# A fused layer on Trainium2: another order of loads and splits in the opening of its first stage

## The chip, the cores and the metric

One NeuronCore of a Trainium2 chip runs the kernel. The metric is device time in microseconds of one execution, over the whole kernel; the change touches only its first 60 us or so.

## What is computed

The input x has 8192 tokens (4 sequences of 2048) of 512 numbers, in float32. The reference, cut down:

```python
xn = layernorm(x)                                  # over the 512 numbers of a token
q, k, v = xn @ Wq, xn @ Wk, xn @ Wv                # 16 query heads, 4 key/value heads of 32
att = softmax(causal(q @ k.T) * 32**-0.5) @ v @ Wo
probs = softmax(masked(xn @ gate_w.T))             # 32 experts, 3 of 8 groups kept
# top 6 experts of a token, 96 slots for each expert, expert MLP of width 352
moe = sum over the 6 experts of weight * (silu(g) * u) @ w_down
shared = (silu(xn @ ws_g) * (xn @ ws_u)) @ ws_down # width 704, all tokens
out = x + att + moe + shared
```

## The kernel before, in words

The kernel has four stages: A (layernorm, projections, router and shared expert), M (experts), B (attention) and C (output projection). The change is in `stage_a`.

Stage A takes the tokens in 16 chunks of 512, each of four tiles of 128 tokens (NT = 4), with 512 features as four blocks of 128 (KC = 4). For a chunk VectorE (DVE in the profile) takes statistics of x (L535), their variance (L541, L544), an inverse deviation with ScalarE's square root (ACT, L433) and scales x into `xn` (L565). TensorE (PE) transposes xn block by block (L743); ScalarE copies each block rounded into `x_hi` (L451) and VectorE takes the rest as `x_lo` (L571). Weights are split the same way: ScalarE makes `w_hi` (L441, in `whi`), VectorE `w_lo` (L583, in `wlo`). A product of stage A is then 12 matmuls, hi by hi, lo by hi and hi by lo for each of four blocks (L752).

In a chunk TensorE runs these products in order: the gate (L775 to L778), V, four of Q, K, then eleven of the shared expert, each into one of three banks `acc`, which come free when the earlier product has been taken out. Behind V it waits for ScalarE's copy of the gate's product, `l_f` (L459), to transpose it (L796). The products of Q and K are taken out by ScalarE (`qk_hi`, L456) and VectorE (`qk_lo`, L597, five per chunk); the first shared-expert product needs the third qk_lo, the second the fourth, the third the fifth. After the shared expert come the down products (L836), whose results VectorE adds to `y_sb` (L723).

The weights come in 26 pieces, each staged in one of eight buffers: pieces 0 to 3 are K and V (256 columns), 4 to 7 Q (512 columns), 8 to 19 the shared expert's gate and up weights, 20 to 25 its down weights (KC = 4, NEAR = 8, LATE = 20, NPC = 26). A piece's load waits until VectorE has split the piece that held its buffer.

Each engine executes its own list in order and waits on semaphores; that list is written out by hand. In the opening before the change:

- SyncE (SP): loads of ident, upper, cst and the router weights g_f (L328 to L331, 64 to 66 KB each), x of chunk 0 in one load of 1 MB (L332), a wait for VectorE's seven initial operations, two stores of zeros from xn (L334, L335), the 26 pieces (L339), the fill of the table `tab` (L340, 8 bytes per packet), the store of xn (L342), x of chunk 1 (L343), and then the loop over chunks.
- ScalarE: deviation, the router weights' split, pieces 0 to 7, the four x_hi, pieces 8 to 19, a wait until VectorE has split 20 pieces, and then the body of chunk 0, which takes pieces 20 to 25 in pairs.
- VectorE: constants, statistics to scaling of chunk 0, the router weights' rest, pieces 0 to 7, the four x_lo, pieces 8 to 19, and the body of chunk 0. In that body the statistics of chunk 1, which wait for its x, stand between the second and the third qk_lo.
- TensorE: waits for the constants and all four scaled tiles, transposes, and goes on to the products.

The order on VectorE in the body of chunk 0:

```python
low(1)
if nxt:
    ln_stats(c + 1)
    ln_variance(c + 1)
if begin:
    wlo(range(LATE + 2, LATE + 4))
low(2)
```

Of the kernel before, what the change touches and what calls it, by code (L numbers as in the profile page):

```python
# [30 lines left out]
T = B * S  # L31
NH, NKV, HD = 16, 4, 32
GROUP = NH // NKV
KC = D // P
CH = 512
NT = CH // P
# [5 lines left out]
E, TOPK, NG, TG, CAP, I = 32, 6, 8, 3, 96, 352  # L42
# [108 lines left out]
def stage_a(nc, t, car):  # L151

    ctx = ExitStack()
    with ctx:
# [6 lines left out]
        def sem(name):  # L161
            return ctx.enter_context(nc.semaphore(name))


        w_hi, w_lo, x_hi, x_lo, x_sb, xn, y_sb, ident, v_f, v_t, sil, h_sb = (
            car[n] for n in ("w_hi", "w_lo", "x_hi", "x_lo", "x_sb", "xn", "y_sb", "ident", "v_f", "v_t", "sil", "h_sb"))
        d_hi = sb("d_hi", [P, FM, D], F32R)
        d_lo = sb("d_lo", [P, FM, D], F32R)
        g_f = sb("g_f", [P, KC, E])
        gw = sb("gw", [P, KC, 2 * E], F32R)  # L170
        uppf = sb("uppf", [P, P])
        before = sb("before", [P, P], BF16)
        ones = sb("ones", [P, P], BF16)
        cst = sb("cst", [P, 2 * E + NG * NG + NT])
# [50 lines left out]
        cst_in = sem("cst_in")  # L225
        w_in = [sem(f"w_in{n}") for n in range(2 * NT)]
        g_in = sem("g_in")
# [3 lines left out]
        w_lo_done = sem("w_lo_done")  # L231
        init_v = sem("init_v")
        x_in = sem("x_in")
        xr_in = sem("xr_in")
        xn_out = sem("xn_out")
        qkv_out = sem("qkv_out")
# [2 lines left out]
        tab_init = sem("tab_init")  # L239
# [17 lines left out]
        ln_done = sem("ln_done")  # L257
# [25 lines left out]
        NEAR = 2 * KC  # L283
# [11 lines left out]
        LATE = NPC - FM  # L295
        place = [n % NST for n in range(LATE)] + [0, 1, 2, 3, 5, 6]

        def staged(n):
            return stg[place[n]][:, 0:pieces[n][3]]

        def earlier(n):

            return [m for m in range(n) if place[m] == place[n]]
# [6 lines left out]
        x_d = t["x"].rearrange("(c t p) d -> c p t d", p=P, t=NT)  # L310
# [4 lines left out]
        def chunk(ap, c):  # L315
            return ap[c] if isinstance(c, int) else ap[ds(c, 1)].rearrange("o p t d -> (o p) t d")
# [8 lines left out]

        @block.sync
        def _(sp):
            sp.dma_start(ident[:], t["ident"]).then_inc(cst_in, 16)  # L328
            sp.dma_start(uppf[:], t["upper"]).then_inc(cst_in, 16)
            sp.dma_start(cst[:], t["cst"]).then_inc(cst_in, 16)  # L330
            sp.dma_start(g_f[:], t["w_g"]).then_inc(g_in, 16)  # L331
            sp.dma_start(x_sb[:], chunk(x_d, 0)).then_inc(x_in, 16)  # L332
            sp.wait_ge(init_v, 7)
            sp.dma_start(t["xn"][T:T + CAP, :], xn[0:CAP, 0, :]).then_inc(tab_init, 16)  # L334
            sp.dma_start(t["base"][T:T + CAP, :], xn[0:CAP, 0, :]).then_inc(tab_init, 16)  # L335
            for n, (src, hi, lo, cols) in enumerate(pieces):
                if earlier(n):
                    sp.wait_ge(w_lo_done, earlier(n)[-1] + 1)
                sp.dma_start(staged(n), src).then_inc(w_in[place[n]], 16)  # L339
            sp.dma_start(t["tab"].rearrange("(e s) w -> s e w", s=CAP), empty[:]).then_inc(tab_init, 16)  # L340
            sp.wait_ge(ln_done, NT)
            sp.dma_start(chunk(xn_d, 0), xn[:]).then_inc(xn_out, 16)  # L342
            sp.dma_start(x_sb[:], chunk(x_d, 1)).then_inc(x_in, 16)  # L343

            def body(c, nxt, nxt2):
                sp.wait_ge(ysb_done, c * NT + 2)
                sp.sem_inc(sp_pass, 1)
                sp.dma_start(y_sb[:], chunk(x_d, c)).then_inc(xr_in, 16)
                if not nxt:
                    sp.wait_ge(xn_out, 16 * NC)  # L350
                    sp.wait_ge(xt_done, NC * KC)
                    load_weights(sp, t, 0, car["wgu0"], car["wdn0"], car["w_in"][0])
                sp.wait_ge(qlo_done, c * (NKV + 1) + NKV + 1)
                sp.sem_inc(sp_pass, 1)
                sp.wait_ge(qhi_done, c * (NKV + 1) + NKV + 1)
                sp.sem_inc(sp_pass, 1)
                sp.dma_start(columns(t["q_hi"], c), qk_hi[:, 0:NKV, :].bitcast(F32)).then_inc(qkv_out, 16)
                sp.dma_start(columns(t["q_lo"], c), qk_lo[:, 0:NKV, :].bitcast(F32)).then_inc(qkv_out, 16)
                sp.dma_start(columns(t["k_hi"], c), qk_hi[:, NKV:NKV + 1, :].bitcast(F32)).then_inc(qkv_out, 16)
                sp.dma_start(columns(t["k_lo"], c), qk_lo[:, NKV:NKV + 1, :].bitcast(F32)).then_inc(qkv_out, 16)  # L360
                sp.wait_ge(vt_done, c + 1)
                sp.sem_inc(sp_pass, 1)
                sp.dma_start(chunk(v_d, c), v_t[:]).then_inc(qkv_out, 16)
                if nxt:
                    sp.wait_ge(ln_done, c * NT + 2 * NT)
                    sp.sem_inc(sp_pass, 1)
                    sp.dma_start(chunk(xn_d, c + 1), xn[:]).then_inc(xn_out, 16)
                if nxt2:
                    sp.dma_start(x_sb[:], chunk(x_d, c + 2)).then_inc(x_in, 16)
                if not nxt:  # L370
                    sp.wait_ge(acc_done, NC * NACC)
                    for part in range(JC):
                        load_qk(sp, t, car, 0, 0, part)
                sp.wait_ge(ysb_done, c * NT + NT + 2)
                sp.sem_inc(sp_pass, 1)
                sp.dma_start(chunk(base_d, c), y_sb[:]).then_inc(y_out, 16)
                if nxt:
                    sp.wait_ge(y_out, c * 16 + 16)
                    sp.sem_inc(sp_pass, 1)

            sp.wait_ge(w_lo_done, NPC)
            with sp.Fori(0, NC - 2) as c:
                body(c, True, True)
            body(NC - 2, True, False)
            body(NC - 1, False, False)
            sp.wait_ge(tab_init, 48)
            sp.wait_ge(xn_out, 16 * NC)
            sp.wait_ge(qkv_out, 80 * NC)
# [41 lines left out]
        def _(act):  # L430
            def deviation(c):
                act.wait_ge(var_done, 2 * c + 2)
                nc.scalar.activation(dev[:], var[:], ACT.Sqrt).then_inc(dev_done, 1)  # L433

            deviation(0)

            def whi(ns):

                for n in ns:
                    act.wait_ge(w_in[place[n]], 16 * (len(earlier(n)) + 1))  # L440
                    nc.scalar.activation(pieces[n][1], staged(n), ACT.Copy).then_inc(w_hi_done, 1)  # L441

            act.wait_ge(g_in, 16)
            nc.scalar.activation(gw[:, :, 0:E], g_f[:], ACT.Copy).then_inc(g_hi_done, 1)
            whi(range(NEAR))

            def xhi(c):

                for k in range(KC):
                    act.wait_ge(xt_done, c * KC + k + 1)  # L450
                    nc.scalar.activation(x_hi[:, k, :], xtp[:, k % 2, :], ACT.Copy).then_inc(xhi_done, 1)  # L451

# [40 lines left out]
                    xhi(c + 1)  # L493

            act.wait_ge(init_v, 1)
            xhi(0)
            whi(range(NEAR, LATE))
            act.wait_ge(w_lo_done, LATE)
            body(0, True, True)
# [7 lines left out]
        def _(dve):  # L507
# [21 lines left out]
                            ALU.add).then_inc(init_v, 1)  # L529
            dve.wait_ge(init_v, 7)  # L530

            def ln_stats(c):
                dve.wait_ge(x_in, c * 16 + 16)
                for i in range(NT):
                    V.bn_stats(out=stats[:, i, :], in_=x_sb[:, i, :]).then_inc(x_free, 1)  # L535

            def ln_variance(c):
# [30 lines left out]
            def xlo(c, ks=range(KC)):  # L568
                for k in ks:
                    dve.wait_ge(xhi_done, c * KC + k + 1)  # L570
                    V.tensor_tensor(x_lo[:, k, :], xtp[:, k % 2, :], x_hi[:, k, :].bitcast(F32),  # L571
                                    ALU.subtract).then_inc(xlo_done, 1)


            ln_stats(0)
            ln_variance(0)
            ln_inverse(0)
            ln_scale(0)
            def wlo(ns):

                for n in ns:
                    dve.wait_ge(w_hi_done, n + 1)
                    V.tensor_tensor(pieces[n][2], staged(n), pieces[n][1].bitcast(F32),  # L583
                                    ALU.subtract).then_inc(w_lo_done, 1)

            dve.wait_ge(g_hi_done, 1)
            V.tensor_tensor(gw[:, :, E:2 * E], g_f[:], gw[:, :, 0:E].bitcast(F32), ALU.subtract).then_inc(g_lo_done, 1)
            wlo(range(NEAR))
            xlo(0)
            wlo(range(NEAR, LATE))  # L590

            def body(c, nxt, begin=False):
                count[0] = 0
# [139 lines left out]
        def _(pe):  # L733
            M = nc.tensor.matmul

            def transposes(c, ks=range(KC)):

                pe.wait_ge(ln_done, c * NT + NT)
                for k in ks:
                    if not isinstance(c, int) or c * KC + k >= 2:  # L740
                        pe.wait_ge(xlo_done, c * KC + k - 1)
                    for i in range(NT):
                        last = nc.tensor.transpose(xtp[:, k % 2, i * P:(i + 1) * P],  # L743
                                                   xn[:, i, k * P:(k + 1) * P], ident[:])
                    last.then_inc(xt_done, 1)
# [93 lines left out]
                    last.then_inc(y_done, 1)  # L839

            pe.wait_ge(cst_in, 48)
            transposes(0)
            pe.wait_ge(init_v, 7)
            with pe.Fori(0, NC - 1) as c:
                body(c, True)
# [1075 lines left out]
```

## Time and profile before

| | before |
|---|---|
| median of 3 runs | 3511.58 us (3509.11 to 3514.94) |
| the profiled execution's own time | 3526.04 us |
| span of its profile | 3524.3 us |
| mean granted clock of TensorE | 0.994 |
| TensorE busy | 3451.1 us |
| VectorE busy | 2166.8 us |
| ScalarE busy | 1605.0 us |

Times in the profile are in us from the start of the span. A row of a timeline gives start, duration, engine, line, operation, what it writes and reads, and how many instructions were merged; in brackets stands how long the engine had been idle and what released it. A row of windows gives, for a stretch, each engine's busy time, the granted clock of TensorE (1.00 is 2.4 GHz, 0.50 is 1.2 GHz), the mean busy share of the DMA engines and the rate.

### The profile page before, as it was taken

The page shows a single profiled execution, that of the slowest core. Times are in us where ns is not written, and L with a number is a line of the kernel's source. Part 1 is how long each engine was busy: PE and PEld are TensorE (multiplying, and loading weights), DVE is VectorE, ACT ScalarE, POOL GpSimd, SP SyncE. Part 2 cuts the span into 40 slices and gives each one's busy share as a digit, 9 for nine tenths or more (in the row PEclk, how much of TensorE's full clock was granted, in tenths as well). Part 3 has the DMA queues.
Part 4 walks back from the last instruction along what each step waited for, and adds up shares of the span by engine and source line. Part 5 has one row for each costly group of instructions (what it writes and reads, how often), then busy time and mean ns, then how long its engine had stood idle before and what let it go on. Part 6 is the DMA issues. An engine that isn't in the chain of part 4 may idle for free. (4 is left out here: it accounts for less than half of the span.)

```text
span 3524.3 us, 57377 instructions
## 1 busy us (share of the span) xinstructions
PE 3451.1 (98%) x19864; PEld 2227.0 (63%) x19864; DVE 2166.8 (61%) x5314; ACT 1605.0 (46%) x3331; POOL 2068.9 (59%) x1598
## 2 busy tenths in 40 slices
PE   7999999999997999999999999999999999999999
PEld 5788787877876555555555555555555555555487
DVE  6455454545543333677777777777777777777444
ACT  3232222223221111566666666666666666666611
POOL 0332432333244232688878978797889789878800
PEclk9999999999998999999999999999999999999999
DMA  6223233323325998322022212212320222030187
GB/s 181 93 98 119 93 104 113 104 93 101 121 75 145 318 307 270 68 68 62 23 68 65 52 36 68 65 34 57 68 62 25 69 65 64 23 81 28 31 306 246
DMA packets 265834, 358.70 MB, mean 102 GB/s; under 512 B 95452, under 2 KB 105308, under 8 KB 265624
## 3 DMA queue, kind: packets, MB, share of 16 engines
q1 hardware_dynamic: 235912, 326.38, 31.1%
q0 software_dynamic: 17920, 12.82, 1.8%
q10 hardware_dynamic: 11792, 16.82, 1.3%
q8 instruction: 117, 1.92, 0.2%
q14 instruction: 93, 0.76, 0.1%
HBM read 234.18 MB, written 121.38 MB: 101 GB/s over the span
## 5 line engine op out<-in xcount | busy, mean ns | idle before, releaser
L1528 ACT ACTIVATE prb<-banks 128x512 f32<-128x512 f32 (+3 forms) x2560 | 1158.6, 560 | 638.0 <-PE banks L1625 632.6
L1552 DVE TENSOR_REDUCE mx<-banks 128x1 f32<-128x512 f32 x1496 | 957.6, 681 | 333.6 <-PE banks L1610 333.6
L397 POOL DMA_INDIRECT tab_s<-pay,slot x384 | 377.5, 983 | 745.0 <-DVE tokf L695 480.0
L1470 POOL TENSOR_TENSOR rows<-rows,prb 128x1024 f32<-128x1024 f32 x252 | 595.8, 2389 | 0.0
L1555 DVE CUSTOM_DVE_ANT_0 banks<-banks,bias 128x384 f32<-128x384 f32 x981 | 498.7, 525 | 116.1 <-PE banks L1610 114.9
L1637 PE MATMUL ops<-prb,vst 128*32 128x512 f32 (+3 forms) x5120 | 557.2, 534 | 3.2 <-POOL prb L1451 3.2
L1625 PE MATMUL banks<-w_hi,x_hi 97*128 97x512 f32 (+2 forms) x1280 | 494.8, 397 | 2.3 <-DVE ones_b L1545 1.7
L1625 PE MATMUL banks<-w_lo,x_lo 97*128 97x512 f32 (+2 forms) x1280 | 484.5, 396 | 1.2 <-ACT prb L1528 0.5
L1610 PE MATMUL banks<-x_lo,w_lo 96*128 96x512 f32 (+2 forms) x1280 | 463.6, 375 | 0.0
L1610 PE MATMUL banks<-x_hi,w_hi 96*128 96x512 f32 (+2 forms) x1197 | 436.9, 377 | 0.0
L752 PE MATMUL acc<-x_hi,w_hi 128*128 128x512 f32 x1088 | 430.5, 396 | 6.3 <-DVE qk_lo L597 6.3
L752 PE MATMUL acc<-x_hi,w_lo 128*128 128x512 f32 x1088 | 425.3, 391 | 0.0
L752 PE MATMUL acc<-x_lo,w_hi 128*128 128x512 f32 x1088 | 425.0, 391 | 0.0
L1625 PEld LDWEIGHTS banks<-w_hi,x_hi 97*128 97x128 f32 x1280 | 242.0, 189 | 212.5 <-issue 123.2
L1625 PEld LDWEIGHTS banks<-w_lo,x_lo 97*128 97x128 f32 x1280 | 239.3, 188 | 212.7 <-issue 116.1
L1464 POOL TENSOR_TENSOR rows<-prb 128x1024 f32<-128x1024 f32 x128 | 303.7, 2394 | 100.7 <-ACT prb L1528 100.7
L1451 POOL TENSOR_SCALAR_AFFINE_SELECT prb<-prb 128x256 f32<-128x256 f32 x512 | 199.6, 408 | 204.2 <-ACT prb L1528 200.7
L1470 POOL TENSOR_TENSOR third_sum<-third_sum,prb 128x1024 f32<-128x1024 f32 x126 | 301.2, 2390 | 0.0
L1637 PEld LDWEIGHTS ops<-prb,vst 128*32 128x32 f32 x5120 | 133.6, 109 | 253.6 <-ACT prb L1528 129.6
L1610 PEld LDWEIGHTS banks<-x_lo,w_lo 96*128 96x128 f32 x1280 | 242.5, 190 | 42.1 <-DVE mx L1552 20.3
L1610 PEld LDWEIGHTS banks<-x_hi,w_hi 96*128 96x128 f32 x1197 | 228.0, 191 | 40.5 <-DVE mx L1552 19.7
L752 PEld LDWEIGHTS acc<-x_hi,w_hi 128*128 128x128 f32 x1088 | 205.4, 189 | 50.4 <-DVE qk_lo L597 7.0
(174 smaller groups left out, 4205.5 us busy)
## 6 DMA issues: line engine op xcount, KB each, us to landing
wgu<-in_e_gu SPq DMA_DIRECT2D x24, 1408.0 KB
rows<-in_x SPq DMA_DIRECT2D x16, 1024.0 KB
xn_s<-rows SPq DMA_DIRECT2D x16, 1024.0 KB, 5.1
y_sb<-in_x SPq DMA_DIRECT2D x16, 1024.0 KB
q_hi_s<-qk_hi SPq DMA_DIRECT2D x16, 1024.0 KB
q_lo_s<-qk_lo SPq DMA_DIRECT2D x16, 1024.0 KB
base<-y_sb SPq DMA_DIRECT2D x16, 1024.0 KB
w_hi<-q_hi_s SPq DMA_DIRECT2D x64, 256.0 KB, 8.2
```

Of the source, the lines that this page charges most:

```text
L397: nc.gpsimd.indirect_dma_start(t["tab"], bass.IndirectOffsetOnAxis(ap=slot[:, i, k:k + 1], axis=0), pay[:, i, k, :], None, bounds_check=E ...
L752: last = M(acc[0:width, i % ACCB, :], w[:, k, col:col + width], x[:, k, :], start=(n == 0), stop=(n == 3 * KC - 1))
L1451: nc.gpsimd.affine_select(out=blk, in_=blk, compare_op=ALU.is_ge, fill=0.0, base=0, pattern=[[0, 2], [1, P]], channel_multiplier=-1).then_ ...
L1464: nc.gpsimd.tensor_tensor(acc4, prb[:, slot(bg, f, pr)], prb[:, slot(bg, f + 1, pr)], ALU.add).then_inc(add_done, 1)
L1470: nc.gpsimd.tensor_tensor(acc4, acc4, prb[:, slot(bg, n, pr)], ALU.add).then_inc(add_done, 1)
L1528: nc.scalar.activation(prb[:, slot(bg, k, h // 2), h % 2, q0:CH], bank("score", bg, GROUP * k + h)[:, q0:CH], ACT.Exp, scale=SCALE).then_i ...
L1552: V.tensor_reduce(mx[:, h * NKT + qt, j:j + 1], held[:, 0:wr], AX.X, ALU.max).then_inc(mred_done, 1)
L1555: V.tensor_tensor_reduce(held[:, 0:wr], held[:, 0:wr], bias[:, CH - wr:CH], 1.0, LOWEST, ALU.add, ALU.max, mx[:, h * NKT + qt, j:j + 1]).t ...
L1610: M(bank("piece", bg, n)[:, 0:w], qst[p][0:R3, qt // NT, h, qt % NT * P:(qt % NT + 1) * P], kst[p][0:R3, k0:k0 + w], start=True, stop=True ...
L1625: M(bank("score", bg, u)[:, q0:CH], kst[p][0:R3 + 1, kt * P:(kt + 1) * P], qst[p][0:R3 + 1, j, h, q0:CH], start=True, stop=True).then_inc( ...
L1637: last = M(ops[HD * h:HD * (h + 1), q0:CH], vst[p][:, kt, :], prb[:, slot(bg, k, h // 2), h % 2, q0:CH], start=(kt == 0), stop=(r == 3), s ...
```

## The change

In the opening, SyncE loads x of chunk 0 first, in four loads of one tile with a semaphore each. The constants, the router weights and the two stores of zeros are issued by ScalarE, which for the stores waits only for VectorE's four fills. VectorE takes statistics tile by tile as they land, and TensorE's first block of transposes starts on each tile when it is scaled. ScalarE splits pieces 0 to 3, then x blocks 0 and 1, pieces 4 to 7, and x blocks 2 and 3; VectorE takes x blocks 0 and 1, pieces 0 to 3, x blocks 2 and 3, and then all others. SyncE loads x of chunk 1 ahead of piece 20, after the scaling of chunk 0, where it was loaded after the store of xn.

```diff
 SyncE
-            sp.dma_start(ident[:], t["ident"]).then_inc(cst_in, 16)
-            sp.dma_start(uppf[:], t["upper"]).then_inc(cst_in, 16)
-            sp.dma_start(cst[:], t["cst"]).then_inc(cst_in, 16)
-            sp.dma_start(g_f[:], t["w_g"]).then_inc(g_in, 16)
-            sp.dma_start(x_sb[:], chunk(x_d, 0)).then_inc(x_in, 16)
-            sp.wait_ge(init_v, 7)
-            sp.dma_start(t["xn"][T:T + CAP, :], xn[0:CAP, 0, :]).then_inc(tab_init, 16)
-            sp.dma_start(t["base"][T:T + CAP, :], xn[0:CAP, 0, :]).then_inc(tab_init, 16)
+            for i in range(NT):
+                sp.dma_start(x_sb[:, i, :], x_d[0][:, i, :]).then_inc(x_first[i], 16)
             for n, (src, hi, lo, cols) in enumerate(pieces):
+                if n == LATE:
+                    sp.wait_ge(ln_done, NT)
+                    sp.dma_start(x_sb[:], chunk(x_d, 1)).then_inc(x_in, 16)
                 if earlier(n):
                     sp.wait_ge(w_lo_done, earlier(n)[-1] + 1)
                 sp.dma_start(staged(n), src).then_inc(w_in[place[n]], 16)
             sp.dma_start(t["tab"].rearrange("(e s) w -> s e w", s=CAP), empty[:]).then_inc(tab_init, 16)
-            sp.wait_ge(ln_done, NT)
             sp.dma_start(chunk(xn_d, 0), xn[:]).then_inc(xn_out, 16)
-            sp.dma_start(x_sb[:], chunk(x_d, 1)).then_inc(x_in, 16)
 ScalarE
+            act.dma_start(cst[:], t["cst"]).then_inc(cst_in, 16)
+            act.dma_start(uppf[:], t["upper"]).then_inc(cst_in, 16)
+            act.dma_start(ident[:], t["ident"]).then_inc(cst_in, 16)
+            act.dma_start(g_f[:], t["w_g"]).then_inc(g_in, 16)
+            act.wait_ge(init_v, 4)
+            act.dma_start(t["xn"][T:T + CAP, :], xn[0:CAP, 0, :]).then_inc(tab_init, 16)
+            act.dma_start(t["base"][T:T + CAP, :], xn[0:CAP, 0, :]).then_inc(tab_init, 16)
             deviation(0)
...
-            whi(range(NEAR))
+            whi(range(KC))
...
             act.wait_ge(init_v, 1)
-            xhi(0)
+            xhi(0, (0, 1))
+            whi(range(KC, NEAR))
+            xhi(0, (2, 3))
             whi(range(NEAR, LATE))
 VectorE
-            def ln_stats(c):
-                dve.wait_ge(x_in, c * 16 + 16)
+            def ln_stats(c, begin=False):
+                if not begin:
+                    dve.wait_ge(x_in, c * 16)
                 for i in range(NT):
+                    if begin:
+                        dve.wait_ge(x_first[i], 16)
                     V.bn_stats(out=stats[:, i, :], in_=x_sb[:, i, :]).then_inc(x_free, 1)
...
-            ln_stats(0)
+            ln_stats(0, True)
...
-            wlo(range(NEAR))
-            xlo(0)
-            wlo(range(NEAR, LATE))
+            xlo(0, (0, 1))
+            wlo(range(KC))
+            xlo(0, (2, 3))
+            wlo(range(KC, LATE))
 TensorE
-            def transposes(c, ks=range(KC)):
-                pe.wait_ge(ln_done, c * NT + NT)
+            def transposes(c, ks=range(KC), begin=False):
+                if not begin:
+                    pe.wait_ge(ln_done, c * NT + NT)
...
                     for i in range(NT):
+                        if begin and k == 0:
+                            pe.wait_ge(ln_done, i + 1)
...
-            transposes(0)
+            transposes(0, begin=True)
```

## Rows read from the trace of the kernel before

**Rows 1.** The page, engines' busy time and share of the span

```profile
PE 3451.1 (98%) x19864; PEld 2227.0 (63%) x19864; DVE 2166.8 (61%) x5314; ACT 1605.0 (46%) x3331; POOL 2068.9 (59%) x1598
```

**Rows 2.** What TensorE waited for, whole span: us in total, times, longest

```profile
PE xtp L743 <- DVE rows L565: 15.6, 1, 15.6
PE yp L836 <- DVE y_sb L723: 11.9, 7, 2.4
PE acc L752 <- DVE qk_lo L597: 6.3, 1, 6.3
```

**Rows 3.** Timeline of SyncE, 0 to 54 us (issues)

```profile
0.83 0.39 SPq L328 DMA_DIRECT2D ident<-in_ident  x1
...
2.68 0.43 SPq L332 DMA_DIRECT2D rows<-in_x  x1
...
31.89 4.36 SPq L342 DMA_DIRECT2D xn_s<-rows  x1
36.29 0.51 SPq L343 DMA_DIRECT2D rows<-in_x  x1
```

**Rows 4.** Timeline of VectorE, 8 to 32 us

```profile
9.02 2.47 DVE L535 BATCH_NORM_STATS2 stats<-rows 128x6 f32<-128x512 f32 x4 [4.78 <-DMA rows<-in_x]
...
13.50 1.92 DVE L565 TENSOR_SCALAR rows<-rows,mv,rstd 128x512 f32<-128x512 f32 x4
...
15.53 1.43 DVE L583 TENSOR_TENSOR w_lo<-y_sb,w_hi 128x256 fp32r<-128x256 f32 x4
...
21.81 0.69 DVE L571 TENSOR_TENSOR x_lo<-xtp,x_hi 128x512 fp32r<-128x512 f32 x1 [1.24 <-ACT x_hi L451]
...
28.09 1.96 DVE L583 TENSOR_TENSOR w_lo<-y_sb,w_hi 128x384 fp32r<-128x384 f32 x4
```

**Rows 5.** Timeline of all engines, 0 to 40 us: gate, l_f, first Q

```profile
23.61 0.66 PE L776 MATMUL acc<-x_hi,gw 128*64 128x512 f32 x1 [1.61 <-DVE x_lo L571]
...
30.08 0.59 ACT L459 ACTIVATE l_f<-acc 64x512 f32<-64x512 f32 x1 [0.81 <-DVE w_lo L583]
...
31.28 0.50 PE L752 MATMUL acc<-x_hi,w_hi 128*128 128x512 f32 x1
```

**Rows 6.** Timeline of VectorE, 33 to 61 us

```profile
37.95 0.68 DVE L597 TENSOR_TENSOR qk_lo<-acc,qk_hi 128x512 fp32r<-128x512 f32 x1
46.90 2.47 DVE L535 BATCH_NORM_STATS2 stats<-rows 128x6 f32<-128x512 f32 x4 [8.27 <-DMA rows<-in_x]
...
51.22 0.69 DVE L597 TENSOR_TENSOR qk_lo<-acc,qk_hi 128x512 fp32r<-128x512 f32 x1
...
55.39 0.69 DVE L597 TENSOR_TENSOR qk_lo<-acc,qk_hi 128x512 fp32r<-128x512 f32 x1
...
58.69 0.68 DVE L597 TENSOR_TENSOR qk_lo<-acc,qk_hi 128x512 fp32r<-128x512 f32 x1
```

**Rows 7.** Timeline of TensorE, 15 to 60 us: restart, third shared-expert product

```profile
51.96 0.79 PE L752 MATMUL acc<-x_hi,w_hi 128*128 128x512 f32 x1 [6.31 <-DVE qk_lo L597]
...
59.42 0.50 PE L752 MATMUL acc<-x_hi,w_hi 128*128 128x512 f32 x1
```

**Rows 8.** Windows: length, busy PE, PEld, DVE, ACT, POOL, then clock, DMA share, GB/s

```profile
5.00:9.00 4.00, 0.00 (x0) 0.00 (x0) 0.00 (x0) 0.00 (x0) 0.00 (x0) 1.00 1.04 348
...
52.00:56.00 4.00, 4.00 (x10) 3.13 (x11) 3.61 (x19) 0.00 (x0) 0.00 (x0) 0.51 0.27 70
...
573.00:578.00 5.00, 2.65 (x12) 1.85 (x11) 2.12 (x4) 1.08 (x2) 0.97 (x1) 1.00 0.01 0
```

**Rows 9.** DMA issues, 0 to 60 us: count, KB each, us from issue to landing

```profile
base<-rows SPq DMA_DIRECT2D x1, 192.0 KB, 5.2
...
ident<-in_ident SPq DMA_DIRECT2D x1, 64.0 KB, 1.9
...
tab_s<-empty SPq DMA_DIRECT2D x1, 24.0 KB, 10.9
```

**Rows 10.** Timeline of VectorE, 157 to 169 us: second addition to y_sb, second chunk

```profile
166.50 0.69 DVE L723 TENSOR_TENSOR y_sb<-yp,y_sb 128x512 f32<-128x512 f32 x1 [8.58 <-PE yp L836]
```

More of the change, by code:

```diff
@@ L233, in stage_a @@
         x_in = sem("x_in")
+        x_first = [sem(f"x_first{i}") for i in range(NT)]
         xr_in = sem("xr_in")
@@ L444, in _, with xhi @@
             nc.scalar.activation(gw[:, :, 0:E], g_f[:], ACT.Copy).then_inc(g_hi_done, 1)
-            whi(range(NEAR))
-            def xhi(c):
-                for k in range(KC):
+            whi(range(KC))
+            def xhi(c, ks=range(KC)):
+                for k in ks:
                     act.wait_ge(xt_done, c * KC + k + 1)
```

## Prediction

> **What bounds the kernel now.** I read the page's engine totals first [rows 1]: TensorE is busy for 3451.1 of 3524.3 us, so only its idle time, some 73 us, can be won, and a change of one opening can touch no more than its own share of that. The list of what TensorE waited for [rows 2] says where that idle time lies. Two of its entries are in this opening: 15.6 us before its first transpose, until VectorE has normalized x, and one wait of 6.31 us for VectorE's split of a product (qk_lo). A third, 11.9 us in seven waits for y_sb, recurs in the later chunks, which the diff leaves alone. What counts is thus when TensorE gets through the first chunk; from 59.42 on it runs without a gap until well into the second.
>
> The opening, in order of time. SyncE issues the four small loads at 0.83 to 2.64 and x only at 2.68 [rows 3]. VectorE begins its statistics at 9.02, when all of x is there, ends the scaling of x at 15.42 (13.50 + 1.92), and then splits weights and x almost without a pause to 30.05 (28.09 + 1.96) [rows 4]. ScalarE may empty the first product (l_f) only after the twentieth weight split: it starts at 30.08. TensorE, which began the gate product at 23.61 at half clock, starts the first Q product at 31.28, right after l_f [rows 5]. So VectorE's chain, and not TensorE, sets the date of Q; I count from there (Q = 31.28).
>
> The hole. VectorE ends the second qk_lo at 38.63 and then stands 8.27 us for the second chunk's x, at 46.90. The third qk_lo comes 5.01 us after that arrival (51.22 + 0.69), the fourth 9.18, the fifth 12.47 [rows 6]. TensorE runs dry at 45.65, restarts at 51.96 and begins the third shared-expert product at 59.42 [rows 7]. The x it waited for was issued at 36.29, behind an xn store whose issue alone took 4.36 us [rows 3], itself behind the small-packet fill of tab, 10.9 us to landing [rows 9].
>
> **The change part by part.**
>
> x first, by tile: the four tiles take the four issue slots from 0.83 on, so the last is issued at 2.64 and not 3.11. Bounds for the last tile's landing: late, 2.64 + 5.91 (now from the end of x's issue to 9.02) = 8.55; early, 0.83 + 1.9, a first landing as ident's [rows 9], plus 1 MB at 348 GB/s [rows 8] = 2.7 + 3.0 = 5.7. I take 7.0, about the middle: the issue is earlier and the 384 KB of zero stores stand beside x for less of its time, but the small loads now share the engines with it. The Trainium skill's page DMA: Bandwidth & Descriptors (section Issuing engines are not separate DMA queues) speaks against more: loads issued from several engines run on the same 16 DMA engines and interleave, so a second queue saves only issue time. By that rule the late bound, 8.55, would be the landing; it is a rival below.
>
> By tile, three of the four statistics run under the transfer: the last starts at 7.1 where it now starts at about 10.8 (9.02 + three steps of 0.6) [rows 4]. Everything to the end of the scaling follows at the same distance, so that goes from 15.42 to 11.7: 3.75 us earlier. Covers: the small loads keep their issue slots, on ScalarE, idle until the deviation anyway; if their sharing holds the constants back by 1 to 2 us, VectorE's three small initial operations start at 5 to 6, and the price is up to 0.8 us. The second store of zeros is now issued on ScalarE's sixth slot, at about 3.1; with the 5.2 us of today's [rows 9] it lands by 8.3, ahead of the scaling at 9.8. ScalarE's first table load moves behind its issues, to 3.6 to 4.9; free, as the deviation comes at 8.5.
>
> x split ahead of most weights: the same instructions in another order on ScalarE and VectorE, about 13.1 us of work on VectorE. Now it waits 1.4 us in them, mostly 1.24 before the third x_lo [rows 4]. In the new order the first x_lo has no weight splits in front, so it waits for a transpose and ScalarE's split (1.1), and the third stands behind four weight splits of ScalarE (0.6): I take 2.0 in all, 0.5 worse; bounds 0 and 2.3 (three waits of 1.24 instead of one). Staging buffers come free 3 us later relative to the scaling, so the next weights are issued at about 14.9 and on; I reckon their landings end 0 to 1 us ahead of their use, and a late one is inside these bounds. TensorE's gate starts at about 18, its V product ends at about 25, and then it stands 2.5 us for l_f, which no longer hides in the product. That wait costs nothing while the clock holds: the rows show the granted clock at 1.00 over a wait of 2.4 us later on, and at 0.51 after the 6.31 us one [rows 8].
>
> So l_f, and Q with it, come 3.75 - 0.5 = 3.25 us earlier: Q at 28.0.
>
> Second x ahead of the down weights: it goes to SyncE behind the twentieth weight load, at about 23; its wait for the scaling is long satisfied, and what is queued behind it (six down-weight loads, the tab fill, the xn store) has slack: ScalarE takes the first of them only after its copy of the first Q product. Landing: at the price of today's 10.6 us (36.29 to 46.90) [rows 3, 6] at 33.6, without the tab traffic at about 29; VectorE gets there at Q + 7.35 = 35.4. The 8.27 us wait goes to zero either way. What is late next: the third qk_lo at Q + 7.35 + 5.01 = Q + 12.36, needed at Q + 14.37 (2.0 spare); the fourth at Q + 16.5, needed one product later at Q + 17.1 (0.6 spare); the fifth at Q + 19.8, needed at Q + 19.85 (level). So TensorE starts the third shared-expert product at Q + 19.9 where it now starts at Q + 28.14: 8.25 us, the 6.31 us wait and the nine matmuls at the half clock (1.2 GHz instead of 2.4) behind it, 1.8 us [rows 7, 8].
>
> Sum: 3.25 + 8.25 = 11.5 us. The later stages follow TensorE, so it should stay. The profiled execution took 3526.04 us (span 3524.3), and would take 3514.5; it lies 14.5 us above the median of the three runs, 3511.58, for which I forecast 3500.1.
>
> **The rivals.**
>
> Same transfers, no sooner: x lands at 8.55 by the shared engines. The last statistics then start at 8.6, 2.2 us earlier than now, the opening gives 1.7 and the whole 10.0: 3501.6. For it: x took 5.9 us from its issue. Chance 0.16.
>
> The clock falls in TensorE's new 2.5 us wait before l_f: the first nine Q matmuls cost 1.8 us more, 3501.9. Against it the 2.4 us wait that left it alone [rows 8]; for it, the Trainium skill (TensorE: Matmul & The Clock Gate, Part 1) says the point of the change varies from run to run. Chance 0.10.
>
> Only half of the second part: the fourth and fifth qk_lo have 0.6 and 0 us to spare, so a slip of VectorE's chain by 3 to 5 us, as when a down-weight load lands late, reopens the wait elsewhere: 4 to 6.5 us gained, 3505 to 3507.5. Chance 0.13. The change does nothing in the end (the start comes earlier and the later stages give it back): 3511.6. Chance 0.05.
>
> Slower: the recurrent wait for y_sb. In one chunk the second addition comes at 166.50, 8.58 us after VectorE was ready, and TensorE loses up to 2.4 us [rows 2, 10]; seven chunks have it. If the new rhythm brought it to fifteen at 2.4 us each, 36 - 11.9 = 24 us would be lost: 3524.2. It decides from eight more such waits on. Against it: no instruction of the loop changes its order. Chance 0.05.
>
> **How the numbers follow.** Forecast 0.51. The range reaches from 3496.5 (x at 5.7 and no more waits on VectorE than now: 13.3 us, and a little for the scatter of the runs, 3509.11 to 3514.94) to 3506.5, which takes in the first two rivals and most of the third. A measurement of this kernel tells about 0.2%, 7 us, from no change. Faster by more needs 3504.5: the forecast, the first two rivals and a little of the third, less some for scatter, 0.77. Same 0.18, slower 0.05.
>
> **What would show it.** Right: statistics in four single steps from about 4.5 to 7.8; scaling at about 9.8; the gate at about 18 at half clock; a wait of 2 to 3 us for l_f; Q at about 28; no wait of VectorE for x, none of TensorE over 1 us between Q and the second chunk; the third shared-expert product at about 48. Wrong: x's last tile after 8.6, a weight split of ScalarE waiting for its load, a qk_lo wait over 3 us, or more y_sb waits than seven.

## The result and the profile after

| | before | after |
|---|---|---|
| median of 20 runs each, taken side by side | 3512.80 us | 3505.89 us |
| lowest to highest | 3507.83 to 3516.99 | 3501.81 to 3510.22 |
| profiled execution (its span) | 3526.04 (3524.3) | 3508.64 (3506.7) |

The ratio is 0.9981, with a 95% interval of 0.9975 to 0.9987: the change gains 6.9 us (4.6 to 8.8) where I forecast 11.5. The median lies inside the range, 0.6 us from its upper end, 3506.5. The gain is clear of zero, but just short of the 0.2% (7.0 us) that I had set as the bound between faster and the same; by that bound it is the same, to which I gave 0.18. One of the 28 executions of before that stand beside the first four experiments below took 9945 us, and their ratios leave it out.

The two profiled executions differ by 17.4 us, and that must not be read as the gain. These are two rows of TensorE's waits in the profile after, whole span (us in total, times, longest):

```profile
PE xtp L755 <- DVE rows L573: 13.0, 1, 13.0
PE smp L808 <- ACT l_f L462: 5.6, 1, 5.6
```

The wait for qk_lo of [rows 2] is gone, a wait of 5.6 us for l_f is new, and the seven waits for y_sb, 11.9 us, are not in the list any more. No part of the diff touches those. The first gate matmul of the second and of the sixteenth chunk shows how much they are. TensorE's timeline of before:

```profile
102.14 0.39 PE L776 MATMUL acc<-x_hi,gw 128*64 128x512 f32 x1
...
1058.10 0.39 PE L776 MATMUL acc<-x_hi,gw 128*64 128x512 f32 x1
```

and of after:

```profile
98.13 0.39 PE L788 MATMUL acc<-x_hi,gw 128*64 128x512 f32 x1
...
1040.24 0.39 PE L788 MATMUL acc<-x_hi,gw 128*64 128x512 f32 x1
```

The second chunk starts 4.0 us earlier, the sixteenth 17.9. So 4.0 us came out of the opening that was changed, and 13.9 us out of the fourteen chunks between, whose code is the same. From the one to the other it is 956.0 us in the profile of before, 942.1 in that of after, and 941.7 to 942.1 in the nine profiles of the experiments below. Those 13.9 are most of the 14.5 us by which the profiled execution of before lay above its median. Below, a kernel whose second chunk starts no earlier than before's (the opening alone) has no y_sb wait in its profile and the median of before. The waits thus belong to that one execution of before, and the opening is what there is to explain.

In the opening the timeline of VectorE after, 0 to 56 us (start, length, engine, line, operation; in brackets the idle time before and who ended it), shows the constants late and the statistics in one run:

```profile
7.42 0.23 DVE L530 CAST before<-uppf 128x128 bf16<-128x128 f32 x1 [5.68 <-DMA ident<-in_ident]
...
7.83 2.47 DVE L543 BATCH_NORM_STATS2 stats<-rows 128x6 f32<-128x512 f32 x4
...
12.32 1.92 DVE L573 TENSOR_SCALAR rows<-rows,mv,rstd 128x512 f32<-128x512 f32 x4
...
15.50 1.48 DVE L579 TENSOR_TENSOR x_lo<-xtp,x_hi 128x512 fp32r<-128x512 f32 x2 [1.06 <-ACT x_hi L454]
...
27.75 0.69 DVE L591 TENSOR_TENSOR w_lo<-four,w_hi 128x512 fp32r<-128x512 f32 x1 [0.61 <-ACT w_hi L444]
...
31.31 0.56 DVE L591 TENSOR_TENSOR w_lo<-y_sb,w_hi 128x384 fp32r<-128x384 f32 x1 [1.00 <-ACT w_hi L444]
...
42.92 2.46 DVE L543 BATCH_NORM_STATS2 stats<-rows 128x6 f32<-128x512 f32 x4
```

The scaling is 1.2 us earlier than in [rows 4], not 3.75. From its end to the end of the weight splits VectorE needs 17.6 us (14.24 to 31.87), where it needed 14.6 (15.42 to 30.05). The second chunk's statistics (42.92) wait for nothing, where they stood 8.27 us [rows 6]. The DMA issues of after, 0 to 20 us (KB each, us to landing), give the reason for the late constants: 5.6 us for ident, against 1.9 in [rows 9].

```profile
cst<-in_cst ACTq DMA_DIRECT2D x1, 66.0 KB, 3.4
uppf<-in_upper ACTq DMA_DIRECT2D x1, 64.0 KB, 3.7
ident<-in_ident ACTq DMA_DIRECT2D x1, 64.0 KB, 5.6
```

The reason for the longer splits stands on ScalarE. What it waited for in the first 35 us: five and three weight loads, 5.0 us, where before it waited for one, 0.6 us.

```profile
ACT w_hi L444 <- DMA y_sb<-in_w_a: 3.5, 5, 1.1
ACT w_hi L444 <- DMA four<-in_w_a: 1.5, 3, 0.7
```

In TensorE's timeline after, 0 to 60 us, the l_f wait is 5.58 us, and the first Q matmul behind it takes 0.79 us instead of 0.50 [rows 5]:

```profile
20.42 0.66 PE L788 MATMUL acc<-x_hi,gw 128*64 128x512 f32 x1 [2.21 <-DVE x_lo L579]
...
32.73 0.66 PE L808 MATMUL smp<-ident,l_f 64*128 64x64 f32 x4 [5.58 <-ACT l_f L462]
33.32 0.79 PE L764 MATMUL acc<-x_hi,w_hi 128*128 128x512 f32 x1
...
55.42 0.50 PE L764 MATMUL acc<-x_hi,w_hi 128*128 128x512 f32 x1
```

The windows of after (columns as in [rows 8]) have the clock at 1.00 in the first part of TensorE's wait and at 0.50, the 1.2 GHz level, already before the wait ends at 32.73. Once TensorE goes on there are 11 matmuls in 4 us.

```profile
27.50:31.00 3.50, 0.00 (x0) 0.00 (x0) 2.19 (x4) 1.89 (x5) 0.00 (x0) 1.00 0.97 319
32.00:32.50 0.50, 0.00 (x0) 0.00 (x0) 0.00 (x0) 0.50 (x2) 0.00 (x0) 0.50 1.01 361
34.00:38.00 4.00, 4.00 (x11) 3.13 (x10) 2.21 (x6) 0.00 (x0) 0.00 (x0) 0.50 0.96 189
```

The account of the profile, to the third shared-expert product: scaling 1.2 us earlier, splits 3.0 longer, so l_f at 31.90, 1.8 later; Q at 33.32, 2.0 later. From Q to the third product 22.1 us, where 19.9 was forecast at full clock: 2.2 lost to the clock. The hole that is closed gives 8.25. The sum is 8.25 - 2.0 - 2.2 = 4.0 us, which is 59.42 [rows 7] to 55.42.

### The profile page after: what moved, and what is told of

It is laid out like the page before. It is cut to its first block and busy times, and to the rows that moved or that the text cites. A ratio compares the mean times of both kernels' runs of the same rounds, so it can differ in the third digit from the quotient of the medians.

```text
span 3506.7 us, 57380 instructions
## 1 busy us (share of the span) xinstructions
PE 3451.1 (98%) x19864; PEld 2228.1 (64%) x19864; DVE 2168.5 (62%) x5314; ACT 1605.6 (46%) x3331; POOL 2069.0 (59%) x1598
```

## The experiments

My theory: the second x is worth its whole 8.25 us, and the new opening costs 2 to 4 us instead of giving 3.25, for two reasons, constants that share the DMA engines with x and staging buffers that come free too late. Ratios are against the kernel before, run on the same chip.

| kernel | third product at | median us (runs) | ratio, 95% |
|---|---|---|---|
| before, beside the first four and beside the next four | 59.42 | 3512.31 (28), 3512.47 (18) | 1 |
| second x alone | 51.14 | 3503.62 (10) | 0.9976, 0.9967 to 0.9986 |
| opening alone | 59.51 | 3513.03 (11) | 1.0002, 0.9993 to 1.0011 |
| constants behind the scaling | 54.10 | 3504.99 (11) | 0.9979, 0.997 to 0.9988 |
| old order of the splits | 49.78 | 3503.28 (7) | 0.9973, 0.9962 to 0.9984 |
| old order, constants behind the scaling | 49.47 | 3502.77 (6) | 0.997, 0.9958 to 0.9982 |
| l_f copied early | 49.26 | 3503.95 (7) | 0.9972, 0.9961 to 0.9983 |
| all three | 48.00 | 3501.23 (5) | 0.9964, 0.995 to 0.9978 |
| the changed kernel again | 53.13 | 3506.20 (10) | 0.9983, 0.9974 to 0.9992 |
| x held for the constants | 54.94 | 3508.76 (1; before 3509.20) | |

**Second x alone**, put into the kernel before:

```diff
 for n, (src, hi, lo, cols) in enumerate(pieces):
+    if n == LATE:
+        sp.wait_ge(ln_done, NT)
+        sp.dma_start(x_sb[:], chunk(x_d, 1)).then_inc(x_in, 16)
...
-sp.wait_ge(ln_done, NT)
 sp.dma_start(chunk(xn_d, 0), xn[:]).then_inc(xn_out, 16)
-sp.dma_start(x_sb[:], chunk(x_d, 1)).then_inc(x_in, 16)
```

> Only the second chunk's x is moved ahead of the down weights; the opening is that of before. Theory A (the second x is worth all of its 8.25 us, and the changed opening gave back about 4.3 of it): the first Q product stays at 31.3, VectorE has no wait for x, TensorE none for the third qk_lo, and the third shared-expert product starts at 51.2 instead of 59.42: 8.2 us gained. Rival B (the second x is worth only the 4.0 us seen, the opening is neutral): it starts at 55.4.

VectorE's timeline has the statistics at once behind the second qk_lo, and the third qk_lo at 42.94, 8.3 us earlier than in [rows 6]; the fifth, at 50.41, is 8.3 us earlier too:

```profile
38.63 2.46 DVE L536 BATCH_NORM_STATS2 stats<-rows 128x6 f32<-128x512 f32 x4
...
42.94 0.68 DVE L598 TENSOR_TENSOR qk_lo<-acc,qk_hi 128x512 fp32r<-128x512 f32 x1
...
50.41 0.68 DVE L598 TENSOR_TENSOR qk_lo<-acc,qk_hi 128x512 fp32r<-128x512 f32 x1
```

TensorE's timeline has Q at 31.32 and the third product 19.8 us behind it, the 19.9 of the forecast; 59.42 - 51.14 is 8.3 us, and the median falls by 8.7.

```profile
51.14 0.50 PE L753 MATMUL acc<-x_hi,w_hi 128*128 128x512 f32 x1
```

So this part alone gains as much as the whole change or more; the rest of it costs.

**Opening alone**: the changed kernel with the second x back behind the xn store.

```diff
-    if n == LATE:
-        sp.wait_ge(ln_done, NT)
-        sp.dma_start(x_sb[:], chunk(x_d, 1)).then_inc(x_in, 16)
...
+sp.wait_ge(ln_done, NT)
 sp.dma_start(chunk(xn_d, 0), xn[:]).then_inc(xn_out, 16)
+sp.dma_start(x_sb[:], chunk(x_d, 1)).then_inc(x_in, 16)
```

> All of the change but the second x, which is loaded after the xn store as before. Theory A: l_f at 31.9, Q at 33.3 and at half clock as in the changed kernel; x of the second chunk lands about 1 us later than the 46.9 of before, so that VectorE's wait for it absorbs the loss, and the third shared-expert product starts at 60 to 61, 0.5 to 1.5 us later than before: no measurable difference. The prediction's own sum (opening 3.25 us earlier): Q at 28.0. Rival B: Q at 31.3.

No gain, and no y_sb wait in the profile. TensorE waits for l_f and falls to half clock, and the second x comes late as before, so that TensorE waits a second time, 3.17 us, again with half clock behind it (0.80 us for the first matmul):

```profile
30.54 0.66 PE L807 MATMUL smp<-ident,l_f 64*128 64x64 f32 x4 [4.50 <-ACT l_f L461]
...
51.20 0.80 PE L763 MATMUL acc<-x_hi,w_hi 128*128 128x512 f32 x1 [3.17 <-DVE qk_lo L605]
...
59.51 0.39 PE L763 MATMUL acc<-x_hi,w_hi 128*128 128x512 f32 x1
```

In this kernel l_f was 0.4 us earlier than before (29.70), yet the third product was not: the hole takes up whatever the opening does, since the second x sets the date. I had expected l_f at 31.9 and Q at 33.3 as in the changed kernel; both came 2.2 us sooner (Q at 31.12), which is why the changed kernel is profiled again below.

**Constants behind the scaling**: VectorE waits for the three small loads, and does its three initial operations, only after ln_scale(0).

```diff
-dve.wait_ge(cst_in, 48)
-V.tensor_copy(before[:], uppf[:]).then_inc(init_v, 1)
...
-dve.wait_ge(init_v, 7)
...
 ln_scale(0)
+dve.wait_ge(cst_in, 48)
+V.tensor_copy(before[:], uppf[:]).then_inc(init_v, 1)
...
+dve.wait_ge(init_v, 7)
```

> The changed kernel, with VectorE's wait for the constants and its three small initial operations moved behind the scaling of x. If the constants' landing (7.4) is what holds the statistics: they start at 4.1 on the first tile, the last at 8.1, the scaling at about 10.8 instead of 12.3, and the whole chain follows: l_f at 30.3 instead of 31.9, the third shared-expert product at about 53.8 instead of 55.4. If the weights' loads have a date of their own behind x, the scaling moves but l_f stays at 31.9.

VectorE's timeline now has the single statistics of the forecast, from the first tile on:

```profile
3.96 0.69 DVE L536 BATCH_NORM_STATS2 stats<-rows 128x6 f32<-128x512 f32 x1 [2.23 <-DMA rows<-in_x]
...
8.13 0.69 DVE L536 BATCH_NORM_STATS2 stats<-rows 128x6 f32<-128x512 f32 x1 [1.24 <-DMA rows<-in_x]
...
10.83 1.92 DVE L566 TENSOR_SCALAR rows<-rows,mv,rstd 128x512 f32<-128x512 f32 x4
```

So the constants did hold the statistics. The last tile of x lands at about 8.1, between my 7.0 and the late bound of 8.55, and the scaling comes 2.7 us earlier than before. Yet l_f comes 0.4 us later than before, for ScalarE's timeline shows the last weights late:

```profile
29.37 0.52 ACT L444 ACTIVATE w_hi<-y_sb 128x384 fp32r<-128x384 f32 x1 [1.70 <-DMA y_sb<-in_w_a]
...
30.52 0.59 ACT L462 ACTIVATE l_f<-acc 64x512 f32<-64x512 f32 x1 [0.62 <-DVE w_lo L591]
```

Against the changed kernel's first profile, l_f comes 1.4 us earlier, nearly all of the 1.5 by which the scaling does. Against its second profile (below) it is 0.1 of 1.2, and the third product, 54.10, lies between those of the two. The median is 0.9 us under that of the changed kernel, within the scatter. What the late constants cost at the third product is thus not settled by this kernel.

**Old order of the splits**, with all else as changed:

```diff
 ScalarE
-whi(range(KC))
+whi(range(NEAR))
...
-xhi(0, (0, 1))
-whi(range(KC, NEAR))
-xhi(0, (2, 3))
+xhi(0)
 VectorE
-xlo(0, (0, 1))
-wlo(range(KC))
-xlo(0, (2, 3))
-wlo(range(KC, LATE))
+wlo(range(NEAR))
+xlo(0)
+wlo(range(NEAR, LATE))
```

> The changed kernel with the splits of weights and x in the order of before. If the order is what lost the opening (staging buffers free 2.4 us later, so later loads, so waits of ScalarE and VectorE for weights): the first buffer is free at 14.9, the waits for weights go, l_f starts 14.65 after the end of the scaling (14.2), at 28.9, the V product ends at about 29.5 so that TensorE hardly waits and the clock holds, Q starts at 30.1 and the third shared-expert product at 50.0: 9.4 us gained on the kernel before. If the loads themselves are slower beside the rest, l_f stays above 31.

The first weight load that must wait for a buffer is issued at 15.98 in SyncE's timeline of before, at 17.34 in that of after:

```profile
17.34 1.76 SPq L337 DMA_DIRECT2D y_sb<-in_w_a  x4
```

and at 14.00 here:

```profile
14.00 1.75 SPq L337 DMA_DIRECT2D y_sb<-in_w_a  x4
```

ScalarE copies l_f at 28.76, 3.1 us before the changed kernel, and TensorE's timeline has a wait of 0.96 us, Q at once at full clock, and the third product 5.6 us earlier than in the changed kernel's first profile (3.4 us earlier than in the second, below):

```profile
29.59 0.43 PE L805 MATMUL smp<-ident,l_f 64*128 64x64 f32 x4 [0.96 <-ACT l_f L462]
29.95 0.50 PE L761 MATMUL acc<-x_hi,w_hi 128*128 128x512 f32 x1
...
49.78 0.50 PE L761 MATMUL acc<-x_hi,w_hi 128*128 128x512 f32 x1
```

A window of it behind the l_f wait:

```profile
30.00:34.00 4.00, 4.00 (x19) 3.27 (x19) 2.94 (x8) 0.90 (x2) 0.00 (x0) 1.00 1.06 333
```

19 matmuls in 4 us against 11. Not all of the 3.1 us at l_f is the order: in this profile the constants landed sooner and the scaling starts at 11.53, 0.8 us before the changed kernel's. From the end of the scaling to l_f it takes 15.3 us, against 17.7 and 16.7 in the two profiles of the changed kernel; the half clock behind l_f, which is absent here, makes most of the rest. The medians differ by 2.6 us. So the reordering of the splits turned the opening's gain into a loss. But that gain is small: the second x alone has its third product at 51.14, only 1.4 us later than here.

**Old order and constants behind the scaling**, both edits above:

> The changed kernel with the splits in the order of before and VectorE's constants behind the scaling. If the two repairs add: statistics start at 4, the scaling at about 10.8, l_f 14.65 us after its end plus the 0.4 for the constants (28.0), the third shared-expert product at about 49: 10.5 us gained on the kernel before. If the weights' loads set a date of their own: l_f stays at the 28.8 of the order alone, 9.5 us.

The third product at 49.47 is only 0.3 us before that of the old order alone, and the medians do not tell the two apart. With the buffers in the old order the constants are worth next to nothing.

**l_f copied early**: in the changed kernel, new order and all, ScalarE's copy of l_f moves from behind the twentieth weight split to behind the fourteenth.

```diff
-act.wait_ge(acc_done, c * NACC + 1)
-nc.scalar.activation(l_f[:], acc[0:2 * E, 0, :], ACT.Copy).then_inc(l_done, 1)
+if not begin:
+    act.wait_ge(acc_done, c * NACC + 1)
+    nc.scalar.activation(l_f[:], acc[0:2 * E, 0, :], ACT.Copy).then_inc(l_done, 1)
...
-whi(range(NEAR, LATE))
+whi(range(NEAR, NEAR + 6))
+act.wait_ge(acc_done, 1)
+nc.scalar.activation(l_f[:], acc[0:2 * E, 0, :], ACT.Copy).then_inc(l_done, 1)
+whi(range(NEAR + 6, LATE))
```

> The changed kernel, with ScalarE's copy of the gate's product (l_f) moved from behind all twenty weight splits to behind the fourteenth. If TensorE's wait for l_f and the half clock behind it are what the late splits cost: no wait over 1 us for l_f, the first two Q products run at full clock while the last weights are split, VectorE goes on at once with the router when its splits are done, and the third shared-expert product starts at about 50.7 instead of 55.4, bound then by VectorE's chain of qk_lo: some 4.7 us gained on the changed kernel. If VectorE's weight waits alone set the date, it stays at 54 to 55.

TensorE's timeline: the wait for l_f is 0.29 us, and the chain of VectorE's qk_lo now sets the date, with waits of 0.38, 1.14 and 0.27 us, 1.8 in all.

```profile
26.69 0.44 PE L812 MATMUL smp<-ident,l_f 64*128 64x64 f32 x4 [0.29 <-ACT l_f L505]
...
41.81 0.50 PE L768 MATMUL acc<-x_hi,w_hi 128*128 128x512 f32 x1 [0.38 <-DVE qk_lo L610]
...
45.98 0.50 PE L768 MATMUL acc<-x_hi,w_hi 128*128 128x512 f32 x1 [1.14 <-DVE qk_lo L610]
...
49.26 0.50 PE L768 MATMUL acc<-x_hi,w_hi 128*128 128x512 f32 x1 [0.27 <-DVE qk_lo L610]
```

So the weights that land late cost TensorE at most these 1.8 us by themselves; what costs more is that l_f stands behind them in ScalarE's order.

**All three**: old order, constants behind the scaling, l_f early.

> Old order of the splits, constants behind the scaling, and l_f early, with x by tile and the second x ahead. VectorE's chain is then the bound: its splits end at about 27.7, the router follows at once, and the third shared-expert product starts at about 47 to 48: 11.5 to 12.5 us gained on the kernel before. If TensorE is the bound instead, l_f early adds nothing to the 49 of the other two repairs.

```profile
48.00 0.50 PE L765 MATMUL acc<-x_hi,w_hi 128*128 128x512 f32 x1 [0.27 <-DVE qk_lo L607]
```

That row of TensorE's timeline is 11.4 us earlier than before, and the median 11.2 us lower. This kernel has the earliest third product and the lowest median here, 4.7 us under that of the changed kernel; with five runs its interval overlaps those of the other kernels that gain.

**The changed kernel again**, to see how far the opening differs between executions:

> The changed kernel once more, nothing altered, to see how far its opening varies between executions: the copy with the second x at its old place had the same opening up to l_f and showed it at 29.7 instead of 31.9, with the constants at 6.8 instead of 7.4. If that is ordinary scatter of the loads, this look shows l_f between 29.5 and 32 and the third shared-expert product between 53 and 55.5; if the late second x made the difference, l_f stays at 31.9.

TensorE's timeline of this profile:

```profile
31.49 0.66 PE L808 MATMUL smp<-ident,l_f 64*128 64x64 f32 x4 [4.50 <-ACT l_f L462]
32.08 0.79 PE L764 MATMUL acc<-x_hi,w_hi 128*128 128x512 f32 x1
...
53.13 0.50 PE L764 MATMUL acc<-x_hi,w_hi 128*128 128x512 f32 x1
```

The same kernel has the third product at 53.13 and not at 55.42: l_f comes at 30.66, 1.2 us earlier, and the half clock costs 1.2 us (53.13 - 32.08 - 19.9) instead of 2.2. The clock falls both times. Over two profiles the change gives 4.0 and 6.3 us up to here, and the medians show 6.9 and 6.3.

**x held for the constants**: SyncE issues x only when the small loads have landed.

```diff
 SyncE
+sp.wait_ge(cst_in, 48)
 for i in range(NT):
     sp.dma_start(x_sb[:, i, :], x_d[0][:, i, :]).then_inc(x_first[i], 16)
```

> The changed kernel, with SyncE's first loads of x held back until the three constants have landed, so that these three loads from ScalarE's queue run with no x beside them. If sharing the DMA engines with x made the constants late (5.6 us from issue to landing of ident, where it took 1.9 on SyncE before): about 1.9 to 2.2 us each, all landed by 3.9 to 4.2. If ScalarE's queue is the slower one: 3.4 us or more each, landed after 5.

The DMA issues, 0 to 20 us, from the same queue as in the changed kernel:

```profile
cst<-in_cst ACTq DMA_DIRECT2D x1, 66.0 KB, 1.9
uppf<-in_upper ACTq DMA_DIRECT2D x1, 64.0 KB, 1.9
ident<-in_ident ACTq DMA_DIRECT2D x1, 64.0 KB, 2.3
```

Without x beside them they land in 1.9 to 2.3 us, as before; so it was the sharing with SyncE's loads, x and the first weights behind it, and not ScalarE's queue. The Trainium skill, DMA: Bandwidth & Descriptors (section Issuing engines are not separate DMA queues), states that loads issued from several engines run on the same DMA engines. These rows agree: 5.6 us against 2.3 for the same 64 KB. Holding x back gives nothing, though: its last tile then lands at 9.9, the scaling starts at 12.60 (12.32 as changed), and the third product is at 54.94.

## Why the prediction was right or wrong

**x first, by tile** (3.75 us to the scaling): measured 1.2, in the second profile 1.4. Two sizes were off. The landing of x was 8.1 (seen where the constants stand behind the scaling) and not 7.0. The larger miss was the constants: I priced their sharing at 0 to 0.8 us, by three small operations that start at 5 to 6; they started at 7.42, and all four statistics stood behind them. I had bounded the delay of the loads and not asked what is queued behind the wait for them. With that wait moved, the scaling came at 10.83 (forecast 9.8), and the remaining 1.0 us is the later landing of x. Nor does an earlier scaling reach Q in full: with the old order and the constants behind the scaling it is 2.9 us earlier than before, and the third product 1.7 us earlier than with the second x alone.

**x split ahead of most weights** (0.5 us worse, bounds 0 to 2.3): this step failed. It cost 3.0 us in the profile after, outside the bounds, and 2.0 in the second profile, inside them. I saw rightly that the buffers come free about 3 us later relative to the scaling: the first reload came at 17.34, 3.1 us behind the scaling's end, where I had 3.2 (14.9 behind 11.7). What failed is the margin that I gave the loads, 0 to 1 us ahead of their use: ScalarE waited 5.0 us for eight of them in one profile and 3.8 in the other, a sign that I had listed for being wrong. That the old order brings l_f to 15.3 us behind the scaling's end (17.7 and 16.7 as changed), with all else as changed, shows the cause.

**TensorE stands 2.5 us for l_f and the clock holds**: it stood 5.58 and 4.50 us, because the gate product moved ahead (20.42 for 23.61) while l_f did not, and the clock fell in both. This is the rival to which I gave 0.10; its price, 1.8 us, was 2.2 and 1.2. The row from which I argued, 2.4 us without a fall [rows 8], stays true, as do waits of 0.96 and 1.22 us without one; but 3.17 us, in the opening alone, had one. The Trainium skill, TensorE: Matmul & The Clock Gate (Part 1), states that the point at which the clock rises under matmuls varies from run to run. The two profiles agree: the half clock behind l_f cost 2.2 us in one and 1.2 in the other.

**Second x ahead of the down weights** (8.25 us): right, 8.3 by itself, with the third product at Q + 19.8. What is late next came out nearly as I had it: with l_f out of the way the later qk_lo, to which I gave 0.6 and 0 us to spare, set the date (waits of 1.14 and 0.27 us), but the third, to which I gave 2.0, was also late by 0.38.

**The rivals.** No sooner by shared engines (3501.6): the sharing is real, but it struck the constants more than x. Half of the second part (3505 to 3507.5): the median, 3505.89, lies there, but for other reasons; the second part came whole. That the forecast range holds the result is luck to that extent: its upper end was drawn for this rival, and the loss in the opening filled the same room. Slower by y_sb: those waits did not multiply; they are in no profile but that of before. I had read them as part of the kernel. They were most of the 14.5 us between the profiled execution and the median, and the text had both numbers.

The sum: forecast 3.25 + 8.25 = 11.5; measured to the third product -4.2 + 8.25 = 4.0 in one profile, -1.95 + 8.25 = 6.3 in the other, 6.9 us by the medians. A third product at about 48, as forecast, needed the old order of splits, the constants behind the scaling and an early l_f together. The medians gain more than the first profile because that execution, 3508.64 us, itself lies 2.75 us above the changed kernel's median. Left open are the spread of the opening, which two profiles do not give, and whether the second x, loaded among the last weights, delays them: the opening alone, without it, has l_f 16.1 us behind the scaling's end, against 17.7 and 16.7 with it. ScalarE's waits for the last four weight pieces do not decide it: 0.57 and 1.04 us in the first profile with it, none in the second and none without it.

## What to carry to other kernels

When splits or copies are reordered, work out when each staging buffer comes free and when the load into it is issued: work on the first data put ahead of the weights delays every later weight load, and whatever stands behind those loads on the same engine. When a load goes first, look up which wait the work on it is queued behind, since the small loads beside it can become the late ones, as they did here. Where a profiled execution lies above the median by as much as the gain in question, look for waits that only it has before taking a difference of two profiles as the effect.

## What was not expected of the hardware

- Three loads of 64 to 66 KB landed in 3.4 to 5.6 us beside 1 MB of x and the first weights on another engine's queue, and in 1.9 to 2.3 us when x was held back.
- Waits of 3.17 and 4.50 us (the opening alone), 4.50 and 5.58 us (the changed kernel) had TensorE at half clock behind them. In the longest of them the granted clock read 1.00 up to 31.0 and 0.50 from 32.0 on, before TensorE went on at 32.73.
- The opening of one and the same kernel differed by 2.3 us at the third shared-expert product (53.13 and 55.42) between two profiles.
